# Gated cross-attention and feed-forward on one core: the turned rows move by 608 bytes in SBUF

**Profiler page.** How to read it: one execution, slowest core, us unless ns; L and a number is a source line. 1 busy time by engine, 2 the same in 40 slices (tenths; PEclk the granted TensorE clock), 3 DMA queues, 4 the chain that set the end, 5 groups by cost and what they waited for, 6 DMA issues and landing times.

```text
span 1167.7 us, 15594 instructions
## 1 busy us (share of the span) xinstructions
PE 1102.7 (94%) x5433; PEld 845.6 (72%) x5433; DVE 631.1 (54%) x1039; ACT 389.9 (33%) x614; POOL 343.0 (29%) x344
## 2 busy tenths in 40 slices
PE   5778999999989878999999999999999999999998
PEld 3455667666666547888888888888888888888887
DVE  5667788787796647765334335335235235235212
ACT  3467667667667623331121121121111111111110
POOL 4545576676675542202101102102102102012000
PEclk9879999999999989999999999999999999999999
DMA  7665666666655659501002001001000100200000
GB/s 257 154 190 139 180 190 189 203 181 186 210 154 164 186 175 314 155 1 73 1 1 72 1 1 48 25 1 39 33 0 30 42 0 1 72 1 1 37 1 36
DMA packets 61178, 109.20 MB, mean 94 GB/s; under 512 B 9368, under 2 KB 10560, under 8 KB 60608
## 3 DMA queue, kind: packets, MB, share of 16 engines
q1 hardware_dynamic: 58632, 104.11, 29.2%
q10 hardware_dynamic: 2488, 4.34, 1.2%
HBM read 72.51 MB, written 33.55 MB: 91 GB/s over the span
## 4 chain that ended last, share of the span: by engine, by line
PE 61%; DVE 1%; issue 0%; ACT 0%; DVEq 0%
PE ps_y L221 10%; PE ps_y L220 10%; PE ps_z L1228 10%; PE ps_z L1230 10%; PE ps_z L1229 10%; PE ps_y L219 10%; PE ps_h L1242 1%; DVE x_in L1348 0%; DVE x L1311 0%; DVE y_hi L1288 0%; DVE w_lo L177 0%; DVE w_f L171 0%; ACT w_hi L162 0%; DVE y_lo L1290 0%; DVEq L47 0%
## 5 line engine op out<-in xcount | busy, mean ns | idle before, releaser
L1288 DVE CAST y_hi<-y_f 128x512 fp32r<-128x512 f32 x128 | 63.3, 494 | 391.5 <-ACT y_f L1263 391.5
L1263 ACT ACTIVATE y_f<-ps_y,cols 128x512 f32<-128x512 f32 x128 | 88.1, 689 | 552.7 <-PE ps_y L221 552.7
L1228 PE MATMUL ps_z<-w_hi,y_hi 128*128 128x512 f32 x512 | 203.1, 397 | 3.0 <-DVE w_lo L177 3.0
L219 PE MATMUL ps_y<-xt_hi,w_hi 128*128 128x512 f32 x512 | 202.1, 395 | 1.5 <-PEq L256 1.5
L221 PE MATMUL ps_y<-xt_hi,w_lo 128*128 128x512 f32 x512 | 203.4, 397 | 0.0
L220 PE MATMUL ps_y<-xt_lo,w_hi 128*128 128x512 f32 x512 | 202.9, 396 | 0.0
L1230 PE MATMUL ps_z<-w_hi,y_lo 128*128 128x512 f32 x512 | 200.8, 392 | 0.0
L1229 PE MATMUL ps_z<-w_lo,y_hi 128*128 128x512 f32 x512 | 200.4, 391 | 0.0
L219 PEld LDWEIGHTS ps_y<-xt_hi,w_hi 128*128 128x128 f32 x512 | 96.3, 188 | 24.7 <-issue 1.9
L1228 PEld LDWEIGHTS ps_z<-w_hi,y_hi 128*128 128x128 f32 x512 | 96.5, 188 | 23.8 <-DVE w_lo L177 3.4
L220 PEld LDWEIGHTS ps_y<-xt_lo,w_hi 128*128 128x128 f32 x512 | 96.7, 189 | 22.8
(11 more groups left out here) (161 smaller groups left out, 1615.3 us busy)
## 6 DMA issues: line engine op xcount, KB each, us to landing
q_pack<-q_dram SPq DMA_DIRECT2D x96, 256.0 KB, 3.9
x_in<-in_x SPq DMA_DIRECT2D x8, 1024.0 KB, 7.5
q_dram<-q_hi SPq DMA_DIRECT2D x32, 256.0 KB, 2.9
q_dram<-q_lo SPq DMA_DIRECT2D x32, 256.0 KB, 3.3
x_res<-in_x SPq DMA_DIRECT2D x32, 256.0 KB, 3.9
x_dram<-x_out SPq DMA_DIRECT2D x32, 256.0 KB, 4.2
q_raw<-in_L_ffn_fc_q SPq DMA_DIRECT2D x6, 1024.0 KB, 18.6
s_raw<-in_L_ffn_fc_scales SPq DMA_DIRECT2D x6, 1024.0 KB, 17.1
```

What stands on the lines that cost most here:

```text
L219: nc.tensor.matmul(out, s_hi, m_hi, start=(k == 0), stop=False)
L1228: nc.tensor.matmul(ps_z[t][:, :], hi, w2_hi[:, f, :], start=(f == 0), stop=False)
L1263: nc.scalar.activation(y_f[f % 2][:, :], ps_y[f % 2][:, :], ACT.Silu, bias=b1_c[:, f:f + 1]).then_inc(y_f_ready, 1)
```

**Old kernel.**

| tile | before | remainder by 2048 |
|---|---|---|
| `x_in`, `x_norm` | 4096, 12288 | 0 |
| `xt_f0`, `xt_f1` | 20480, 22528 | 0 |
| `xt_hi0`, `xt_hi1` | 24576, 32768 | 0 |
| `xt_lo0`, `xt_lo1` | 40960, 49152 | 0 |
| small tiles | 57344 to 57951 | |
| `wq_hi` and `w1_hi`, `wq_lo` and `w1_lo` | 57952, 90720 | 608 |
| `w2_hi`, `w2_lo` | 123488, 156256 | 608 |
| `wp_hi`, `wp_lo` | 66144, 74336 | 608 |
| `k_hi`, `k_pack` | 98912, 115296 | 608 |
| `y_hi0`, `y_lo0` | 209504, 217696 | 608 |
| `o_hi0`, `o_hi1`, `o_lo0`, `o_lo1` | 205408, 184928, 197216, 213600 | 608 |

**Task.**

```python
x = x + tanh(g_xattn) * attention(layernorm(x), ctx, mask, ...)   # 16 heads of 32, 128 keys
# the feed-forward part, on layernorm(x) again:
h = (x - mu) * rsqrt(var + EPS) * ln_gamma + ln_beta              # rows of 512
y = silu(h @ w1 + fc1_bias)                                       # w1: 512 x 2048, dequantised
z = y @ w2 + fc2_bias                                             # w2: 2048 x 512, dequantised
x = x + tanh(g_ffn) * (residual + 0.5 * z)
```

**Modification.** The four buffers of turned rows are named after the small tiles, no longer before them. The small tiles move down by 32768 bytes, from 57344 to 24576; the turned rows move up by 608 bytes, to 25184, 33376, 41568 and 49760, which is 608 past a multiple of 2048. All other tiles keep their addresses, since the same bytes lie before them. No instruction is added, taken away or moved: on each of the five engines the two programs have the same instructions in the same order, with the same waits, and only addresses differ.

```diff
@@ -90,8 +90,6 @@
         x_in, x_norm = sb("x_in", [P, TT, D], F32), sb("x_norm", [P, TT, D], F32)
         xt_f = [sb(f"xt_f{n}", [P, CHUNK], F32) for n in range(2)]
-        xt_hi = [sb(f"xt_hi{n}", [P, KB, CHUNK], F32R) for n in range(2)]
-        xt_lo = [sb(f"xt_lo{n}", [P, KB, CHUNK], F32R) for n in range(2)]
         stats, mean_var = sb("x_stats", [P, TT, 6], F32), sb("x_mean_var", [P, TT, 2], F32)
...
@@ -99,6 +97,8 @@
         fill_col = sb("fill_col", [P, B], F32)
         ones16 = sb("ones16", [P, HEAD], BF16)
         maxima = [sb(f"maxima{n}", [P, TT, HG], F32) for n in range(2)]
+        xt_hi = [sb(f"xt_hi{n}", [P, KB, CHUNK], F32R) for n in range(2)]
+        xt_lo = [sb(f"xt_lo{n}", [P, KB, CHUNK], F32R) for n in range(2)]
```

**Effect.** The kernel now needs 1.3% less time.

| | before | after |
|---|---|---|
| median of 3 runs | 1169.83 us | 1153.83 us |
| lowest and highest | 1168.03, 1169.94 | 1152.09, 1155.14 |
| profiled execution, whole | 1169.56 us | 1155.14 us |
| span | 1167.7 us | 1153.4 us |
| busy TensorE matmuls | 1102.7 us | 1084.2 us |

The ratio is 0.9867, with a 95% interval of 0.9841 to 0.9892: faster, by 16.0 us in the medians and by 14.4 us between the two profiled executions. The forecast was 1159.0 us, with a range from 1155.5 to 1169.0.

What follows compares the result with a forecast made beforehand. TensorE was taken to bound the kernel, without idling in most of the feed-forward. 1169.56 - 10.0 - 0.8 = 1158.8 us, and as that execution lay 0.27 us below the median, the forecast was 1159.0 us, range 1155.5 to 1169.

Steps and rivals of the forecast that it cites:

- The bound: Feed-forward, 456 to 1156 us: TensorE never idle, so time is the number of matmuls by the cost of each.
- The cause: `ps_y` matmuls: 233.3 ns against 226.7 ns because moving and stationary operands start at different remainders by 2048.
- The first term: `ps_y` in the feed-forward: 0.08 us less a step over 125 steps, 10.0 us, bounds 8.8 to 11.3.
- More: Rival: attention gives all 2.6 us, or the first three `ps_z` matmuls get cheaper too; about 1156 us or less; 2%.
- The second term: 384 query matmuls in attention: 6.7 ns less each, 2.6 us at most, a third taken, 0.8 us.
- The third term: Writers of the turned rows on ScalarE, VectorE, GpSimd: nothing either way, at most 0.5 us, under 4.39 us of slack.
- No change: Rival: `ps_y` is dear from its far-apart tile pair or twelve sums into one bank; 1169.8 us; 13%.
- Half of it: Rival: only part of the `ps_y` gap closes, as when one kind of rows, high or low, gains; 1164.8 us; 8%.
- Slower: Rival: `ps_y` cost depends on full operand distance and 608 bytes makes bad spacing the rule, 238 ns; 1176.8 us; 7%.

Runs made afterwards that it cites:

- zero: Kernel before plus an unused 1440-byte tile behind the small tiles, so everything behind moves up and the turned rows stay; 1154.25 us, ratio 0.9885.
- y_shift: Kernel after with `y_hi` and `y_lo`, stationary in `ps_z`, moved up by 64 bytes; 1166.54 us, ratio to the kernel before 1.0000.
- hi_only: Kernel before with only `xt_hi` moved behind the small tiles, `xt_lo` staying at remainder 0; 1164.43 us, ratio 0.9981.
- after2: The kernel after once more, unchanged, in more rounds; 1155.64 us over 6 runs, ratio 0.9898 to the kernel before.
- lo_only: Kernel before with only `xt_lo` moved behind the small tiles, `xt_hi` staying at remainder 0; 1163.65 us in one run.
- x480: Kernel after with `maxima` moved behind the turned rows, which then lie at remainder 480, 128 bytes from the weights' 608; 1162.31 us in one run.
- e32: Kernel before with one 32-byte small tile moved in front of the turned rows, which start at remainder 32; 1164.49 us, ratio 0.9976.
- e64: Kernel before with two small tiles (64 bytes) moved in front of the turned rows, which start at remainder 64; 1168.37 us, ratio 1.0005.
- pairs: Kernel after with both operands of `ps_z`, and the raw tiles under `w2`, moved up by 64 bytes; 1157.32 us, ratio 0.9914.

**Why the prediction was right or wrong.**

**The bound.** Right. TensorE without a gap, 125 steps with each step's time the sum of its starts, gave 125 x 0.10 = 12.5 us, and the feed-forward became 12.5 us shorter between its first and last `ps_y` (12.4 us from its fifth step on).

**The cause.** Right in what decides the sign: `ps_y` was dear because its two operands lay at unequal remainders, and went to 226.7 ns, the value read from `ps_z` and from the projection. `zero` and `y_shift` show it as a matter of the pair. But the period is 256 bytes and not 2048, which the forecast did not need.

**The first term, 10.0 us with bounds 8.8 to 11.3.** This is the step that failed: it was mis-sized, and measured 12.5 us, outside its bounds. `ps_y` gave its 0.08 us a step. The other 0.02 us came from the first three matmuls of `ps_z`, for which the prediction blamed ScalarE's read of `ps_y`, since they coincide. In the kernel after, the same read lies beside the same three matmuls and they cost 226.7 ns. In `hi_only` it is eight matmuls that are dear, in `y_shift` the first six of `ps_y`, where ScalarE is at rest. They pay for what went before them. Coincidence in time was taken for cause, from one layout in which both explanations fit. The prediction named this among its cases (*More*, 2%), too cheaply.

**The second term, attention, 0.8 us with bounds 0 and 2.6.** Neither borne out nor refuted. The query matmuls became some 5 ns cheaper and not 6.7, so a second half gained 0.02 to 0.03 us where 0.04 was expected, but no gain at the end of attention can be told from the scatter. The 1.8 us by which attention ended earlier in the profile after belongs to the spread between executions, as `after2` with 438.0 us shows.

**The third term, the writers.** As costed: VectorE's cast and subtraction take 0.43 and 0.69 us as before, and both engines keep over 4.2 us of slack.

**The rivals.** *No change* did not occur, and neither of its reasons holds: in the kernel after, `ps_y` still sums twelve times in a row into one bank, and its two tiles are as far apart but for 608 bytes. A rule of the Trainium skill ("SBUF — State Buffer", section "Who interferes with whom": PE waits on nobody and has ports of its own for its two operands) would also have given no change, and the traces do not agree with it: with no instruction changed, an unequal pair costs 6.6 ns per matmul more. *Half of it* and *Slower* did not occur. Of *Half of it*, `hi_only` and `lo_only` show that equal remainders for one kind of rows bring next to nothing. `x480`, `e32` and `e64` show that other distances cost 5.53 to 5.55 us a step, never much more than before.

**The range.** The sum behind it is a little off: 1169.8 - 11.3 - 2.6 - 0.9 gives 1155.0 us and not 1155.5, and *More* with both of its parts would be 1169.8 - 10.0 - 2.5 - 2.6 = 1154.7 us. Neither would have taken in 1153.8. With 12.5 us for the first term and nothing for attention the forecast would have been 1157.3 us, still 3.5 us above the measured time. These 3.5 us are scatter, for which the prediction had 0.9 us from three runs within 1.9 us. Runs of the kernel after went from 1151.1 to 1157.3 us, those of the kernel before from 1162.8 to 1173.3, and above all the base of 1169.8 us was high: the medians of 25, 11 and 13 later runs lie 2.3 to 3.5 us lower. The 16.0 us of the first comparison are on the large side for that reason. In `after2` the change measured 10.7 us in the medians and 0.9898 in the ratio, which is 11.9 us; there the runs after had the lower clock (0.9808 on the average, 0.9831 before). Over all runs and at equal clock it is 13.5 us.

**Left open.** What is carried from one matmul to the next is not shown. The runs show that it appears where reads with unequal remainders by 256 meet, within a matmul or at the border of two products, and that it fades over three to ten equal ones, the last of them alike in `pairs`, `hi_only` and `lo_only`. That the meeting is of a weight load and the stream over it is my reading; a change of remainder from one stream to the next would do for `pairs` as well, though not for `y_shift`, where no stream changes. Whether it is a phase between the two reads, or something in the way that loads run ahead, no run tells apart. The distances tried are 0, 32, 64, 96 and 128 past a multiple of 256; none between 128 and 256 was. Nor did any run bring the 226.7 ns lower.

**What to carry to other kernels.**

Where TensorE runs without a gap, take the cost of a matmul from start to start and compare products of the same shape; here a difference of 3% with the other engines at rest came from where the operands lay. For fp32r products like these, let the stationary and moving fp32r operands of all products that follow each other start at the same remainder by 256 bytes, with the small tiles gathered in front of them all or a gap after the small tiles: one unequal product spends the gain of its neighbours too. And compare kernels by a step of the trace or at equal clock when the gain is near the scatter: three runs each gave 16.0 us here for 13.5. When a cost coincides with another engine's work, look for a stretch with the one and without the other before giving it a cause.

**What the runs showed of the hardware.**

On this chip, with TensorE's clock granted in full (2.4 GHz), a 128x128 by 512 fp32r matmul in an unbroken stream cost 226.7 ns where stationary and moving operand had the same remainder by 256 bytes, and 232 to 234 ns on the average of a product where they had not (distances of 64, 128, 544, 576 and 608 bytes). I had not expected that the effect outlives its cause: two unequal meetings per step of 24 matmuls (`pairs`) cost 0.05 us, eight matmuls of the next product were slow in `hi_only`, though their own operands were equal, and ten behind the border in `pairs`, the last eight with the same distances to the nanosecond. Nor had I expected a period as short as 256 bytes, with 128 bytes still dear (5.53 us against 5.44 us a step). The scatter between runs of one kernel went with the mean granted clock, 0.78 us for each 0.001 of it.
